# Two-layer graph convolution and a mixture of experts: count groups in pairs, a deeper gate pipeline, earlier bias loads, later stores

## The edit

Five things. (1) In the build stage the tensor and scalar queues go by pairs of groups: two groups (16 small matmuls), then the 12 or 13 sum matmuls of both, then the gather chunks of both; ScalarE evicts two groups, then writes the bytes of both. (2) GFIRST is 2 for 1: the gathered tiles start one step later, in the build and the product stage. (3) In the project stage the first store of h's rows follows the load of tile 20, not of tile 8. (4) The gate stage has its layer-norm root, its normalization and its gate matmul one pair further from what they read, with more buffers, and loads the expert biases near its end; the route stage waits for one constant before its first vector work. (5) The expert stage gathers into four row buffers for two.

```diff
-GFIRST = 1
+GFIRST = 2
# build_stage, tensor queue
-                        for q in range(GROUPS):
-                            if t < NN:
...
+                        for pair in range(0, GROUPS, 2):
+                            for q in (pair, pair + 1):
+                                if t < NN:
+                                    pe.wait_ge(s_one, t * (2 * GROUPS) + 2 * (q + 1))
+                                    wait(pe, s_ev, t * GROUPS + (q - RING + 1))
...
                             if 1 <= t <= NN:
-                                first, end = eighth(q)
+                                first, end = eighth(pair)[0], eighth(pair + 1)[1]
...
-                            for n in chunks_at(t, q):
-                                gather_sum(pe, n, m, g, s)
+                            for q in (pair, pair + 1):
+                                for n in chunks_at(t, q):
+                                    gather_sum(pe, n, m, g, s)
# build_stage, scalar queue
+                                for q in (pair, pair + 1):
+                                    act.wait_ge(s_group, t * GROUPS + (q + 1))
+
+                                    act.activation(counts[r][:, :, q * 16:(q + 1) * 16].rearrange("p h (v d) -> p h v d", d=BD),
...
+                            for q in (pair, pair + 1):
+                                if 1 <= t <= NN and q not in BY_VECTOR:
...
# project_stage, sync queue
-                    if t >= 8 and t % 2 == 0:
-                        store_h(sp, (t - 8) // 2, m, s)
-                for b in range((NT - 1 - 8) // 2 + 1, NB):
+                    if t >= 20 and t % 2 == 0:
+                        store_h(sp, (t - 20) // 2, m, s)
+                for b in range((NT - 1 - 20) // 2 + 1, NB):
# gate_stage
-    RING = 3
+    RING, X1, MV, XT = 3, 4, 4, 3
...
+                    if b == NB - 6:
+                        sp.dma_start(m.rows1[:], eb1.rearrange("e (c p) -> (e c) p", p=P)).then_inc(s_bias, 16)
+                        sp.dma_start(m.b2[:].rearrange("p e n -> p (e n)"),
+                                     eb2.rearrange("e n -> (e n)").rearrange("(a n) -> a n", a=1).to_broadcast([P, NE * D])).then_inc(s_bias, 16)
                     sp.wait_ge(s_xn, b + 1)
...
+                sp.wait_ge(s_bias, 32)
# scalar queue
-                for b in range(NB + 2):
-                    if b >= 2:
-                        copy(b - 2)
+                for b in range(NB + 4):
                     if b + 2 < NB:
                         normalize(b + 2)
-                    if 1 <= b <= NB:
-                        spread(b - 1)
                     if b < NB:
                         act.wait_ge(s_mv, b + 1)
-                        wait(act, s_rstd, b - 1)
-                        act.activation(root[b % 2][:], mv[b % RING][:, :, 1], ACT.Sqrt, bias=m.eps[:, 0:1]).then_inc(s_root, 1)
+                        wait(act, s_rstd, b - 2)
+                        act.activation(root[b % 3][:], mv[b % MV][:, :, 1], ACT.Sqrt, bias=m.eps[:, 0:1]).then_inc(s_root, 1)
+                    if 2 <= b < NB + 2:
+                        spread(b - 2)
+                    if b >= 4:
+                        copy(b - 4)
# tensor queue: back(b + 2), then the transposes of pair b - 2 (before: b - 1, and last), then the gate matmuls of pair b - 4 (before: b - 2)
...
# vector queue
-                for b in range(NB + 3):
+                for b in range(NB + 5):
...
-                    a = b - 1
+                    a = b - 2
...
-                    a = b - 3
+                    a = b - 5
# route_stage: rows1 (its load and its buffer) is gone
-                dve.wait_ge(s_ready, 10)
-                step(dve.tensor_copy(rank[:], rank_i[:]))
-                step.later(dve.tensor_copy(tile_f[:], tile_i[:]))
-                step.later(dve.tensor_copy(column[:], column_i[:]))
...
+                dve.wait_ge(s_rank, 1)
+                step.later(dve.tensor_copy(rank[:], rank_i[:]))
...
# expert_stage: the load of b2 and the wait for it are gone
-    XE, YE, WE = 2, 3, 3
+    XE, YE, WE = 4, 3, 3
...
-                gather(0)
+                for t in range(XE - 1):
+                    gather(t)
                 for t in range(MT + 3):
-                    if t + 1 < MT:
-                        gather(t + 1)
+                    if t + XE - 1 < MT:
+                        gather(t + XE - 1)
```

More of the change, by code:

```diff
@@ L892, in _ @@
                     for t in range(NN + 2):
-                        a, k = t - 2, edge_tail(t)
-                        for q in range(GROUPS):
-                            if t < NN:
[L896 to L902, removed]
+                        a, b, k = t - 2, t - 1, edge_tail(t)
+                        for pair in range(0, GROUPS, 2):
[3 more added lines that the diff above has]
+                                    wait(pe, s_ev, t * GROUPS + (q - RING + 1))
+                                    for v in range(2):
+                                        for c in range(4):
+                                            last = pe.matmul(group_ps[q % RING][:, 4 * v + c, 0:KEYS], lo1[q % AHEAD][:, v, :, c],
+                                                             key1[q % AHEAD][:, 2 * v + c // 2, :, c % 2], start=True, stop=True)
+                                    last.then_inc(s_group, 1)
                             if 1 <= t <= NN:
-                                first, end = eighth(q)
-                                b = t - 1
-                                if q == 0:
+                                first, end = eighth(pair)[0], eighth(pair + 1)[1]
+                                if pair == 0:
                                     pe.wait_ge(s_ev, t * GROUPS)
@@ L913, in _ @@
                                     last.then_inc(s.sum, 1)
-                            for n in chunks_at(t, q):
-                                gather_sum(pe, n, m, g, s)
-                            if q == 2 and k is not None:
+                            for q in (pair, pair + 1):
+                                for n in chunks_at(t, q):
+                                    gather_sum(pe, n, m, g, s)
+                            if pair == 2 and k is not None:
                                 stream_transpose(pe, k, m, s)
-                            if q == 6 and a >= 0:
+                            if pair == 6 and a >= 0:
                                 stream_transpose(pe, a, m, s)
@@ L925, in _ @@
                         a, k = t - 2, edge_tail(t)
-                        for q in range(GROUPS):
-                            if q == 0 and k is not None:
+                        for pair in range(0, GROUPS, 2):
+                            if pair == 0 and k is not None:
                                 stream_low(act, k, m, s)
-                            if q == 4 and a >= 0:
+                            if pair == 4 and a >= 0:
                                 stream_low(act, a, m, s)
@@ L936, in _ @@
                                     wait(act, s_byte_v, (t - 1) * len(BY_VECTOR))
[L937 to L949, removed]
+                                for q in (pair, pair + 1):
+                                    act.wait_ge(s_group, t * GROUPS + (q + 1))
+                                    act.activation(counts[r][:, :, q * 16:(q + 1) * 16].rearrange("p h (v d) -> p h v d", d=BD),
+                                                   group_ps[q % RING][:, :, 0:KEYS].rearrange("p v (h d) -> p h v d", d=BD),
+                                                   ACT.Copy).then_inc(s_ev, 1)
+                            for q in (pair, pair + 1):
+                                if 1 <= t <= NN and q not in BY_VECTOR:
+                                    r = (t - 1) % 2
+                                    if q == 0:
+                                        act.wait_ge(s_ev, t * GROUPS)
+                                    byte_room(act, t - 1, q)
+                                    first, end = eighth(q)
+                                    act.activation(bytes_[q % BYTES][:, 0:end - first, :], counts[r][:, first:end, :].bitcast(F32), ACT.Copy).then_inc(s_byte, 1)
+                            if pair == 2 and k is not None:
                                 stream_relu(act, k, m, s)
-                            if q == 6 and a >= 0:
+                            if pair == 6 and a >= 0:
                                 stream_relu(act, a, m, s)
@@ L1449, in gate_stage @@
         zt, zn = sb("zt_gate", [P, 2, 2, P], 4), sb("zn", [P, 2, 2, P], RING)
-        xin, x1, xn, xnT = (sb(n, [P, 2, D], k) for n, k in (("x_gate", RING), ("x1_", RING), ("xn", RING), ("xnT", 2)))
-        st, mv = sb("ln1_stats", [P, 2, 6], 2), sb("ln1_mv", [P, 2, 2], RING)
-        root, rstd, back_by = sb("ln1_root", [P, 2], 2), sb("ln1_rstd", [P, 2], 2), sb("ln1_shift", [P, 1], 2)
+        xin, x1, xn, xnT = (sb(n, [P, 2, D], k) for n, k in (("x_gate", RING), ("x1_", X1), ("xn", RING), ("xnT", 2)))
```

(62 more changed lines are left out.)

46 lines of the change are left out of this document (20 added, 26 removed).

## What the kernel has to compute

```python
# 6250 nodes of 256 features, 206250 edges (100000 drawn pairs in both directions, and a loop per node)
def _gcn_conv(z, W, b, row, col, n):
    norm = _gcn_norm(row, col, n)
    h = z @ W
    msg = h[row] * norm[:, None]
    return jax.ops.segment_sum(msg, col, num_segments=n) + b
...
    z = _gcn_conv(x, W0, b0, row, col, n)
    z = _batchnorm(jax.nn.relu(z), g0, bt0)
    z = _gcn_conv(z, W1, b1, row, col, n)
    z = _batchnorm(jax.nn.relu(z), g1, bt1)
...
def _L0_ffn_ref(x, gate_w, gate_b, w1, b1, w2, b2, gamma, beta):   # 16 experts, 2 per token, 256 -> 512 -> 256
    gate_logits = x @ gate_w + gate_b
    topk_vals, topk_idx = jax.lax.top_k(gate_logits, K)
    topk_w = jax.nn.softmax(topk_vals, axis=-1)
    h = jax.nn.relu(jnp.einsum('bsh,ehf->bsef', x, w1) + b1)
    expert_out = jnp.einsum('bsef,efh->bseh', h, w2) + b2
    sel = jnp.take_along_axis(expert_out, topk_idx[:, :, :, None], axis=2)
    moe = jnp.sum(topk_w[..., None] * sel, axis=2)
    y = x + moe
    ...
x = x + _L0_gnn_ref(_layernorm(x, axis=-1), edge_index, ...)
x = x + _L0_ffn_ref(_layernorm(x, axis=-1)[None], ...)[0]
```

## Where the time went without the edit

| stretch | what runs | PE busy | ACT busy | DVE busy | granted clock | DMA, GB/s |
|---|---|---|---|---|---|---|
| 400 to 600 | build stage | 199.91 of 200 | 129.22 | 146.03 | 1.00 | 191 |
| 890 to 910 | project stage, start | 16.84 of 20 | 12.77 | 10.92 | 0.84 | 268 |
| 910 to 930 | project stage | 19.44 of 20 | 15.39 | 14.87 | 1.00 | 373 |
| 950 to 960 | product stage, start | 3.11 of 10 | 4.43 | 4.43 | 0.55 | 321 |
| 1150 to 1400 | product stage | 250.00 of 250 | 62.51 | 92.57 | 1.00 | 247 |
| 1560 to 1600 | gate stage | 22.28 of 40 | 24.26 | 24.30 | 1.00 | 182 |
| 1600 to 1660 | end of gate, route | 10.89 of 60 | 4.65 | 34.70 | 0.53 | 262 |
| 1850 to 2120 | expert stage | 265.25 of 270 | 106.29 | 85.66 | 1.00 | 206 |

### One profiled run, no edit

The page is one execution under the profiler, slowest core; times in us unless marked ns, Lnnn a source line. Parts: engine busy times, 40 slices in busy tenths (PEclk is TensorE's granted clock), DMA queues, the critical chain, the costliest instruction groups (busy, mean ns, idle before and its releaser), DMA issues. The chain is left out here.

```text
span 2224.3 us, 37254 instructions
## 1 busy us (share of the span) xinstructions
PE 1887.2 (85%) x11618; PEld 1556.4 (70%) x11618; DVE 1174.3 (53%) x3250; ACT 973.3 (44%) x1762; POOL 1197.6 (54%) x1046
## 2 busy tenths in 40 slices
PE   1578999999999997989999999985527999999940
PEld 1466777777777775668888888864416888989840
DVE  6775777777677774633333333325574333333348
ACT  0464666666666664722222222215513333434334
POOL 5464655666565520057777777703322666666644
PEclk9998999999999998999999999997958999999975
DMA  4487666666666631967777777716595888888868
GB/s 98 134 298 236 189 186 188 191 189 192 181 198 190 187 120 54 327 228 248 244 247 246 245 246 244 252 52 189 162 268 150 204 202 203 210 205 209 204 173 255
DMA packets 265753, 447.34 MB, mean 201 GB/s; under 512 B 36846, under 2 KB 170492, under 8 KB 265428
## 3 DMA queue, kind: packets, MB, share of 16 engines
q0 software_dynamic: 77184, 210.68, 37.3%
q1 hardware_dynamic: 188060, 231.29, 31.4%
q10 hardware_dynamic: 312, 2.92, 0.4%
HBM read 338.52 MB, written 112.68 MB: 203 GB/s over the span
## 5 line engine op out<-in xcount | busy, mean ns | idle before, releaser
L910 PE MATMUL sum_ps_b<-h,counts 128*128 128x512 f32 x1960 | 534.2, 409 | 0.0
L779 POOL DMA_INDIRECT edge_rows_b<-h_rows,edge_src x324 | 382.8, 1182 | 261.1 <-PE edge_sum_ps_b L797 222.9
L779 POOL DMA_INDIRECT edge_rows_p<-h_rows,edge_src x324 | 355.8, 1098 | 291.9 <-DMA h_rows<-h 148.7
L1426 PE MATMUL sum_ps_p<-h,wide 128*128 128x512 f32 x1960 | 497.8, 393 | 10.7 <-DVE wide L1340 10.7
L1426 PEld LDWEIGHTS sum_ps_p<-h,wide 128*128 128x128 f32 x1960 | 365.7, 189 | 86.1 <-DVE wide L1340 11.1
L910 PEld LDWEIGHTS sum_ps_b<-h,counts 128*128 128x128 f32 x1960 | 346.6, 190 | 59.0
L939 ACT ACTIVATE counts<-group_ps 128x784 fp32r<-128x784 f32 x320 | 264.5, 827 | 200.0 <-PE group_ps L900 198.4
L1950 POOL DMA_INDIRECT moe_sums<-ye,slot_target x114 | 181.6, 1593 | 94.7 <-DVE ye L2027 94.4
L853 DVE TENSOR_TENSOR lo_onehot<-iota,loT 128x1024 bf16<-128x1024 f16 x320 | 220.5, 689 | 0.0
L1987 PE MATMUL ye_ps<-ew,hidT 128*128 x912 | 215.6, 379 | 0.0
L900 PEld LDWEIGHTS group_ps<-key_onehot,lo_onehot 128*128 128x128 bf16 x2560 | 146.1, 117 | 85.6 <-issue 35.5
(11 more groups left out here) (289 smaller groups left out, 2709.4 us busy)
## 6 DMA issues: line engine op xcount, KB each, us to landing
expert_w<-in_L_ffn_w SPq DMA_DIRECT2D x114, 512.0 KB, 4.3
bytes_in<-counts SPq DMA_DIRECT2D x40, 784.0 KB, 7.0
counts<-count_bytes SPq DMA_DIRECT2D x280, 96.0 KB
h_rows<-h SPq DMA_DIRECT2D x48, 512.0 KB, 4.3
y_parts<-moe_sums SPq DMA_DIRECT2D x48, 256.0 KB, 3.3
ew<-in_L_ffn_w SPq DMA_DIRECT2D x4, 2048.0 KB, 18.6
moe_sums<-z_b POOLq DMA_DIRECT2D x1, 6784.0 KB, 23.9
z_t<-zt_b SPq DMA_DIRECT2D x49, 128.0 KB
```

Of the source, the lines that this page charges most:

```text
L779: pool.indirect_dma_start(out=g.rows[n % GROWS][:], out_offset=None, in_=m.hrows, in_offset=bass.IndirectOffsetOnAxis(ap=m.edge_src[:, k, ...
L910: last = pe.matmul(sum_ps[b % 2][:], counts[b % 2][:, h, :], m.h[:, h, :, :].rearrange("p a d -> p (a d)"), start=(h == 0), stop=(h == NT ...
L1426: last = pe.matmul(sum_ps[t % 2][:], counts[t % 2][:, h, :], m.h[:, h, :, :].rearrange("p a d -> p (a d)"), start=(h == 0), stop=(h == NT ...
```

## Expected

The prediction took the build stage as bound by TensorE, never idle there. Gains of 14 (pairs), 9 (gathered tiles), 5 (gate), 2 (route) and 3 (expert) less 2 (stores) made 31 us, so 2196 us, range 2182 to 2211.

## Measured

The edit cost 9.1% of the run time.

The changed kernel took 2430.91 us, the median of four runs (2421.23 to 2437.76), against 2226.67 us before: a ratio of 1.0914, 95% interval 1.0875 to 1.0952. It was forecast to be 31 us faster and came out 204 us slower.

What follows compares the result with a forecast made beforehand.

Steps and rivals of the forecast that it cites:

- The step that failed: Build stage: bound by TensorE, never idle there, so only fewer or cheaper TensorE microseconds help; pairs counted as 14 us gained.
- the only danger: Build stage: pairs only bunch ScalarE's evictions and TensorE waits for them; part of a slower case of 2235 us.
- What a switch costs: Build stage: 0.10 to 0.13 us per small-to-wide matmul switch; halving 320 gives 16 to 20 us, 14 counted.
- The clock: Build stage: low clock counted only after the 7.09 us wait for the first gathered rows; 9 us together with that wait.
- Gathered tiles one step later: Build stage: GFIRST 2 takes the first gather chunk off its 7.09 us wait; with the low clock, 9 us gained.
- The gate stage: Root one pair earlier ends VectorE's 1.42 us wait; loads have less lead; 3.65 to about 3.3 us a pair, 5 us gained.
- strongest way to end slower: Gate bound by load latency at over 4.5 us a pair, plus TensorE waiting for bunched evictions: 2235 us; slower overall 0.03.
- The route stage: Route stage starts sooner: 2 us gained.
- The expert stage: Expert stage starts sooner without the bias load beside its first gather: 3 us gained.
- Four row buffers bring nothing more: Expert stage: no gain from four row buffers, TensorE being 98% busy there.
- Later stores in the project stage: Project stage: DMA runs at 373 GB/s once stores are in, and the product's first load waits for the last store; 2 us lost.

## Review

### Why the prediction was wrong

**The main cause of the 204 us: pairing the count groups moved TensorE's transpose of the finished tile to the very end of a step, and VectorE, whose queue has the statistics of that tile ahead of the next one-hots, starved TensorE.** Before, the transpose stood in front of the last count group with its 7 sum matmuls, so that relu, statistics and the next one-hots ran beside them, with 0.06 to 0.13 us to spare in 39 of 40 steps. In pairs it stands behind all 13 sum matmuls and the gather chunks, and TensorE waits 2.3 us at almost every step's end. With the pairs alone on the kernel before, the build stage went from 726.6 to 918.1 us and the kernel took 2419.9 us. With the pairs kept and only the statistics moved three places back in VectorE's queue, the stage took 719.6 us and the kernel 2243.9 us. With only the transpose moved ahead of the pair's sum matmuls the stage took 765.4 us. Of the 182 us that the stage lost, 137 are idle time of TensorE and 45 are longer busy time.

**The step that failed: that in a stage where TensorE is never idle only its own microseconds count.** The prediction read 199.9 us of 200 busy as a bound that the change could not break, and looked at evictions as the only danger: it counted 14 us of gain where the stage lost 182. TensorE was fed through a loop over three engines: transpose, relu, statistics, one-hots. How much slack that loop has is not in the busy share: here it was 0.1 us at the end of a step, under a busy share of 100%. The diff rewrote the order of two queues and left the third, VectorE's, alone. Its condition for the statistics stayed at the last group while what they depend on moved behind that group. The Trainium skill says in "TensorE: Matmul & The Clock Gate", Part 2, that TensorE is the only engine that reorders, and only its weight loads; the trace agrees, since VectorE sat idle for 6.99 us before the statistics with one-hots standing behind them that needed nothing from them.

**What a switch costs was nearly right, what it brings was not.** Half of the switches between small and wide matmuls were reckoned at 16 to 20 us, and 14 were counted. A pair without waits takes 4.13 us against 2 x 2.107 for two single places (medians), and with the statistics moved TensorE's busy time was 12.4 us less than with one group at a time. But that kernel's idle time was 13.4 us more, and the stage came to 719.6 against 719.0 us: the pairs bring nothing even when mended so. The idle time came where VectorE had itself been held up, by the half of the finished sum that ScalarE scales or by the stores of count bytes.

**The clock.** The prediction counted the low clock only for the one wait at the start of the stage. Here the stage had 47 waits of over 2 us. Behind 24 of them the next 12 sum matmuls took 4.03 to 5.47 us, behind the other 23 they took 3.02 to 3.05; behind one of the 24 the granted clock was 0.52 (the 1.2 GHz level) for 3 us. The 45 us of longer busy time are net of what the fewer switches save: with the statistics moved, the same matmuls in the same order were busy 691.6 us at a mean granted clock of 0.99, against 750.3 us at 0.93, so the low clock cost about 59 us. The Trainium skill, "Perfetto Trace Analysis", Matmul Optimizations, says that it is "important that matmuls execute back-to-back in batches"; the trace agrees as far as about half of the waits between batches cost clock, but larger batches were no help when many of them ended in a wait.

**Gathered tiles one step later: right.** 9 us were counted. With the pairs it took the build stage from 918.1 to 908.9 us, which is 9.2; without them from 726.6 to 719.0, which is 7.6.

**The gate stage: the danger was named and mis-sized.** 3.3 us a pair and a gain of 5 us were expected, with the loads said to have less lead; a pair took 5.1 to 5.3 us and the stretch grew by 41 us. The mis-sized term is the lead. ScalarE's work on z of pair b+3 comes in the turn after the normalization of pair b-2, and the load of that z is issued only behind the store of pair b-2: one turn of lead where there were two before, so 3.06 us of each load were bare. With nothing but the stores two turns later in the sync queue, a pair took 2.97 us and the stretch 99.2 us, 11 us less than before the change. The prediction's strongest way to end slower named this stage rightly (loads over 4.5 us a pair), but joined it to bunched evictions for 2235 us in all; the kernel with everything but the pairs took 2241.31 us.

**The route stage: 2 us were counted, 11.6 gained.** The earlier first instruction was seen, but not that TensorE stood still for the expert biases (timeline of the kernel before):

```profile
1613.59 17.10 SPq L1713 DMA_DIRECT2D bias_rows<-in_L_ffn_b  x1
...
1639.44 0.36 PE L1866 MATMUL bias_ps<-ident,bias_rows 64*128 64x64 f32 x1 [27.59 <-DMA bias_rows<-in_L_ffn_b]
...
1639.85 0.22 DVE L1779 COPY b_columns<-bias_ps 128x64 f32<-128x64 f32 x1 [7.45 <-PE bias_ps L1866]
```

The issue of this small load, right behind a copy of 6.4 MB in the same queue, took 17.10 us, and VectorE waited 7.45 us for what hangs on it. In the change the copy holds the next issue just as long (16.76 us), but the route stage waits for nothing behind it. With 2.2 us from the earlier start this makes 9.6 of the 11.6 us. No run moved this load alone.

**The expert stage: 3 us were counted, 15.7 gained.** "Four row buffers bring nothing more, TensorE being 98% busy there" was wrong by 12.8 us: with two buffers and all else alike the stretch took 459.7 us, with four 446.9. Two percent of 435 us are 9 us, and TensorE's waits for gathered rows fell by 8.5 (18.5 to 10.0); the other 4 us are longer busy time, whose cause stays open. The 3 us for the biases out of the way were right (462.9 against 459.7).

**Later stores in the project stage: 2 us against were counted, 4.4 lost.** The first load of the product stage, behind the last store, was issued 70.9 us after the norm for 66.3 before (1139.08 less 1068.2, and 950.08 less 883.8). From 1082 to 1092 us, with the stores still held back, the loads alone moved 150 GB/s. This is read from the traces; the stores were not put back alone.

In sum: 182 us from the pairs net of the gathered tiles, 41 from the gate stage, 4 from the second layer, 3 from the two ends, less 27 gained in route and expert stages, are 203.4, the difference of the two spans.

### What to carry to other kernels

When the issue order of one engine's queue is changed, go through every cross-engine round trip that passes through it (here transpose, relu, statistics, next one-hots) and ask what the engine still has to do while the trip runs; an engine that is 100% busy can be a few instructions of order away from starving. The slack can be read: at each wait, how long before its use the last operand was ready (here 0.1 us at the end of a step, 3 us in its middle). When a stage is made deeper, count in turns the lead that each load has over its use, and keep stores, which wait for the end of the pipeline, from standing in front of loads in the same queue. A share of 98% busy is a price, not a proof: multiply the rest by the length of the stage before calling a buffer useless.

### What the runs showed of the hardware that was not expected

The length of a wait of TensorE did not tell whether it cost clock. Of 47 waits of 2.26 to 2.54 us in the build stage with the pairs, 24 were followed by 12 sum matmuls in 4.03 to 5.47 us and 23 by 12 in 3.02 to 3.05. The granted clock behind two of the 24 was 0.52 from 504 to 507 us, and 0.50 and 0.57 from 467 to 470 and 470 to 474 us. All eight waits in the middle of a step, each followed by a second one of 1.4 us, were among the 24. In the kernel with the transpose first, whose waits after the first two were 0.2 to 1.4 us long, the granted clock was 0.99 from 160 to 870 us.

The first issue on the sync queue behind a 6.4 MB copy took about 17 us whatever its size: 17.10 us for the small load of the biases before the change, and 16.76 us for a load of 2 MB in the change, where the four 2 MB issues took 37.39 us together.
